# Reordered input loads and a split of the patch embeddings around the kernel spectrum

### Which function is being tuned?

```python
h = patches(x) @ W.T + b + pos_emb                      # (64, 16, 256), 768 inputs per patch
h = concat([h, txt], axis=1)                            # (64, 144, 256)
# S4 layer: a long convolution over the 64 images, one kernel of 64 lags per channel
k = irfft(spectrum(log_dt, w, B, P, C))                 # (256, 64)
u = layernorm(h)
h = h + silu(causal_conv(u, k) + u * D)
# feed-forward layer with a router: per batch the 17 best of 144 tokens go through
# attention and a GELU MLP and are scattered back, the others pass through
h = h + routed_block(layernorm(h))
```

### What does the change do?

Three things are moved. The loads: SyncE's queue now carries `s4in`, the inverse transform's table `dft` in pieces of 32 rows and one row, half of the image and half of each text chunk; ScalarE's queue carries `s4c`, the other half of the image, `wT` and the other half of each text chunk; the small rows for position and bias, `cst`, the zero part of `lags` and the store of the taps go over GpSimd's queue. The order of TensorE: three embeddings instead of two stand ahead of the sum of partial fractions, three instead of four behind it, and the idle products now wait for the fourth set of moments. The rows: four of VectorE's eight last rows go to ScalarE (three) and GpSimd (one).

```diff
-ACT_ROWS = {0: (16, 24), 1: (32, 42), 2: (0, 9), 3: (48, 56)}
-POOL_ROWS = {0: (24, 32), 1: (42, 48), 2: (9, 16), 3: (56, 64)}
-DVE_ROWS = (64, 72)
+TEXT_ORDER = (2, 3, 4, 5, 1, 6, 7, 8)
+ACT_ROWS = {0: (16, 24), 1: (32, 42), 2: (0, 9), 3: (48, 56), 4: (64, 67)}
+POOL_ROWS = {0: (24, 32), 1: (42, 48), 2: (9, 16), 3: (56, 64), 4: (67, 68)}
+DVE_ROWS = (68, 72)
...
         def _(sp):
             sp.dma_start(s4in[:, :, :], a["s4in"]).then_inc(s["s4in"], 16)
-            sp.dma_start(s4c[:, :], a["s4c"]).then_inc(s["s4in"], 16)
-            def text(c):
+            sp.wait_ge(s["zdft"], 1)
+            for lo in (0, 64):
+                sp.dma_start(dft[lo:lo + FR - 1, :], a["dft"][0:FR - 1]).then_inc(s["dft"], 16)
+                sp.dma_start(dft[lo + FR - 1:lo + FR, :], a["dft"][FR - 1:FR]).then_inc(s["dft"], 16)
+            sp.dma_start(drow[:, :], a["drow"]).then_inc(s["dft"], 16)
+            sp.dma_start(img[:, 0:KC // 2], a["img"][:, 0:KC // 2]).then_inc(s["img"], 16)
+            for c in TEXT_ORDER:
                 load_text(sp, c, 0)
-
-            sp.dma_start(wT, a["wT"]).then_inc(s["img"], 16)
-            sp.dma_start(img[:, 0:KC // 2], a["img"][:, 0:KC // 2]).then_inc(s["img"], 16)
-            for c in (2, 3):
-                text(c)
-            ones = a["drow"][:, D + S:D + S + P]
-            sp.wait_ge(s["zpos"], 1)
-            for g in range(2):
-                sp.dma_start(which[g:g + 1, 64 * g:64 * g + 64], ones[:, 0:64]).then_inc(s["pos"], 16)
-            sp.dma_start(which[2:3, :], ones).then_inc(s["pos"], 16)
-            sp.dma_start(pos_rows[0:2, :], a["pos_emb"].rearrange("(g j) d -> g (j d)", g=2)).then_inc(s["pos"], 16)
-            sp.dma_start(pos_rows[2:3, :].rearrange("o (j d) -> o j d", d=D),
-                         a["b"].rearrange("(o j d) -> o j d", o=1, j=1).to_broadcast([1, CH, D])).then_inc(s["pos"], 16)
-            for c in (4, 5):
-                text(c)
-            for lo, hi in ((0, FR), (FR, 64), (64, FQ)):
-                sp.dma_start(dft[lo:hi, :], a["dft"][0:hi - lo, :]).then_inc(s["dft"], 16)
-            sp.dma_start(drow[:, :], a["drow"]).then_inc(s["dft"], 16)
-            sp.dma_start(cst, a["cst"]).then_inc(s["dft"], 16)
-            sp.wait_ge(s["nolag"], 1)
-            sp.dma_start(lag_rows(0, S - 1), no_rows).then_inc(s["lag"], 16)
-            for c in (1, 6, 7, 8):
-                text(c)
...
-            sp.wait_ge(s["kk"], 1)
-            sp.dma_start(lag_rows(S - 1, 2 * S - 1), kk.rearrange("p (u c) -> p u c", u=NU)).then_inc(s["lag"], 16)
...
             pe.wait_ge(s["img"], 48)
-            for j in range(2):
+            for j in range(3):
                 embed(j)
...
-            for j in range(2, 6):
+            for j in range(3, 6):
                 embed(j)
...
             pe.wait_ge(s["const"], 80)
+            pe.wait_ge(s["var"], len(SETS) - 1)
             idle_products(WARM, 7)
...
         def _(act):
             fn = act.activation
+            act.dma_start(s4c[:, :], a["s4c"]).then_inc(s["s4in"], 16)
             act.dma_start(img[:, KC // 2:KC], a["img"][:, KC // 2:KC]).then_inc(s["img"], 16)
-            for c in (2, 3):
-                load_text(act, c, 1)
+            act.dma_start(wT, a["wT"]).then_inc(s["img"], 16)
...
-            for c in (4, 5):
+            for c in TEXT_ORDER[0:3]:
                 load_text(act, c, 1)
             act.wait_ge(s["er"], 1)
             fn(er2, er, ACT.Square).then_inc(s["er2"], 1)
-            for c in (1, 6, 7, 8):
+            for c in TEXT_ORDER[3:]:
                 load_text(act, c, 1)
...
+                    if n == 2:
+
+                        act.wait_ge(s["lag0"], 16)
...
+            v.memset(dft[32:64, :], 0.0).then_inc(s["zdft"], 1)
             v.memset(which[0:2, :], 0.0).then_inc(s["zpos"], 1)
...
             pool.memset(no_rows, 0.0).then_inc(s["nolag"], 1)
+            ones = a["drow"][:, D + S:D + S + P]
+            pool.wait_ge(s["zpos"], 1)
+            for g in range(2):
+                pool.dma_start(which[g:g + 1, 64 * g:64 * g + 64], ones[:, 0:64]).then_inc(s["pos"], 16)
+            pool.dma_start(which[2:3, :], ones).then_inc(s["pos"], 16)
+            pool.dma_start(pos_rows[0:2, :], a["pos_emb"].rearrange("(g j) d -> g (j d)", g=2)).then_inc(s["pos"], 16)
+            pool.dma_start(pos_rows[2:3, :].rearrange("o (j d) -> o j d", d=D),
+                           a["b"].rearrange("(o j d) -> o j d", o=1, j=1).to_broadcast([1, CH, D])).then_inc(s["pos"], 16)
+            pool.dma_start(cst, a["cst"]).then_inc(s["cst"], 16)
             pool.wait_ge(s["s4in"], 32)
...
             ins.then_inc(s["rhs"], 1)
+            pool.wait_ge(s["nolag"], 1)
+            pool.dma_start(lag_rows(0, S - 1), no_rows).then_inc(s["lag0"], 16)
...
                 if n == 1:
 
+                    pool.wait_ge(s["kk"], 1)
+                    pool.dma_start(lag_rows(S - 1, 2 * S - 1), kk.rearrange("p (u c) -> p u c", u=NU)).then_inc(s["lag"], 16)
                     pool.wait_ge(s["tix"], 1)
-                    pool.wait_ge(s["lag"], 32)
+                    pool.wait_ge(s["lag0"], 16)
+                    pool.wait_ge(s["lag"], 16)
                     pool.wait_ge(s["emb"], CH // 2)
```

More of the change, by code:

```diff
@@ L247, in build @@
         psum = ctx.enter_context(nc.psum_tensor("psum", [P, 8, 512], F32))
-        names = """const s4in rope img pos act_s4 dve x rhs q g k kk tix nolag lag emb embv var std nrm xna xnp xnv zpos er er2 vres dft
+        names = """const s4in rope img pos act_s4 dve x rhs q g k kk tix nolag lag lag0 cst zdft emb embv var std nrm xna xnp xnv zpos er er2 vres dft
             rwprod rwdot addp conv sil add wload w1load w2load wready amz mload var3 std3 rows w72 wmov idx idxp idxr ind seldg
@@ L973, in kernel_spectrum @@
                 v.wait_ge(s["dft"], 80)
+                v.wait_ge(s["cst"], 16)
                 q = [qs[:, i] for i in range(8)]
```

### What does the profiler show before the change?

How to read it: one execution, slowest core, us unless ns; L and a number is a source line. 1 busy time by engine, 2 the same in 40 slices (tenths; PEclk the granted TensorE clock), 3 DMA queues, 4 the chain that set the end, 5 groups by cost and what they waited for, 6 DMA issues and landing times.

```text
span 417.6 us, 9150 instructions
## 1 busy us (share of the span) xinstructions
PE 289.2 (69%) x3656; PEld 235.0 (56%) x3656; DVE 288.9 (69%) x909; ACT 186.5 (45%) x417; POOL 121.6 (29%) x131
## 2 busy tenths in 40 slices
PE   0047999809998000379697679698977989798890
PEld 0034877709998000368564557576766667576770
DVE  1893667963889999997167999753798367838212
ACT  1150403665777770396615705851457115620500
POOL 0760402740158750347800061200024000300303
PEclk9995999957999555595789987898999999999995
DMA  8999801930500999175940750000000000000000
GB/s 246 301 274 255 159 5 51 421 135 3 205 3 9 299 308 381 48 202 159 356 190 12 202 194 3 2 2 2 2 0 29 3 0 2 28 3 2 27 2 27
DMA packets 10835, 47.51 MB, mean 114 GB/s; under 512 B 3196, under 2 KB 6439, under 8 KB 7591
## 3 DMA queue, kind: packets, MB, share of 16 engines
q1 hardware_dynamic: 7737, 24.84, 20.7%
q10 hardware_dynamic: 944, 10.49, 8.3%
q0 software_dynamic: 2112, 11.61, 7.1%
HBM read 26.80 MB, written 21.10 MB: 115 GB/s over the span
## 4 chain that ended last, share of the span: by engine, by line
PE 40%; DVE 38%; DMA 7%; ACT 7%; issue 5%; SPq 1%; POOL 1%; DVEq 0%; ACTq 0%; POOLq 0%
PE psum L650 8%; DMA work<-in_b 7%; PE psum L639 6%; PE psum L423 6%; PE psum L484 5%; DVE work L1118 4%; DVE st L1097 3%; DVE st L1105 3%; DVE st L1054 3%; PE psum L605 2%; PE psum L570 2%; PE psum L524 2%; PE psum L525 2%; PE psum L629 2%; ACT work L793 1%
## 5 line engine op out<-in xcount | busy, mean ns | idle before, releaser
L798 ACT ACTIVATE work<-psum 128x256 f32<-128x256 f32 (+2 forms) x48 | 18.3, 385 | 69.4 <-PE psum L577 30.7
L484 PE MATMUL psum<-work 64*64 64x72 f32 x1024 | 39.7, 334 | 12.3 <-DVE work L1083 12.3
L484 PEld LDWEIGHTS psum<-work 64*64 64x64 f32 x1024 | 39.5, 213 | 12.7 <-issue 12.7
L423 PE MATMUL psum<-work 128*128 128x256 f32 x96 | 29.0, 464 | 23.1 <-DMA work<-in_img 23.1
L1508 POOL DMA_INDIRECT out_rows<-work,small x16 | 15.8, 987 | 83.5 <-DVE work L1362 79.9
L423 PEld LDWEIGHTS psum<-work 128*128 128x128 f32 x96 | 21.8, 234 | 29.1 <-DMA work<-in_img 23.1
L639 PE MATMUL psum<-h 128*128 128x272 f32 x128 | 31.5, 398 | 6.2 <-ACT h L798 6.2
L650 PE MATMUL psum<-h,work 128*128 128x272 f32 x128 | 32.5, 401 | 0.0
L639 PEld LDWEIGHTS psum<-h 128*128 128x128 f32 x128 | 23.5, 188 | 13.2 <-ACT h L798 8.3
L490 PE MATMUL psum<-vec,ident 128*64 128x72 f32 x4 | 0.7, 338 | 39.4 <-DVE vec L1126 39.4
L778 ACT ACTIVATE h<-h,vec 128x256 f32<-128x256 f32 x40 | 19.8, 590 | 18.0 <-DVE vec L1127 18.0
(11 more groups left out here) (263 smaller groups left out, 707.4 us busy)
## 6 DMA issues: line engine op xcount, KB each, us to landing
out_rows<-h SPq DMA_DIRECT2D x18, 512.0 KB, 6.4
h<-in_txt ACTq DMA_DIRECT2D x8, 512.0 KB, 20.5
h<-in_txt SPq DMA_DIRECT2D x8, 512.0 KB, 17.4
work<-in_img ACTq DMA_DIRECT2D x1, 1536.0 KB, 7.9
work<-in_img SPq DMA_DIRECT2D x1, 1536.0 KB, 21.0
h<-in_w SPq DMA_DIRECT2D x1, 1024.0 KB, 4.9
work<-in_w SPq DMA_DIRECT2D x1, 1024.0 KB, 8.8
work<-in_wT SPq DMA_DIRECT2D x1, 768.0 KB, 13.6
```

The costliest lines, as they stand in the source:

```text
L423: mm(embedded(j), img[:, k, j, :], wT[:, k, :], start=(k == 0), stop=False)
L484: ins = mm(o, toep[h, ch // UCH % UHELD, :, ch % UCH], xn[h, :, ch], start=True, stop=True)
L798: fn(dst, src, func).then_inc(s["eva"], 1)
```

### How fast was the old version?

| | before |
|---|---|
| time, median of 3 runs | 421.33 us (416.16 to 426.81) |
| the profiled execution: its own time, its span | 419.66 us, 417.6 us |
| TensorE busy | 289.2 us (69%) |
| VectorE busy | 288.9 us (69%) |
| ScalarE busy | 186.5 us (45%) |
| GpSimd busy | 121.6 us (29%) |
| moved by DMA | 47.51 MB, mean 114 GB/s |
| queue q1 (SyncE), all of the span | 7737 packets, 24.84 MB |
| queue q10 (ScalarE), all of the span | 944 packets, 10.49 MB |

### Did it help?

Faster: a run takes 2.9% less time than it did.

| | before | after |
|---|---|---|
| time, median of 10 runs | 422.98 us (416.16 to 426.81) | 407.15 us (405.29 to 411.65) |
| ratio, 95% interval | | 0.9706 (0.9646 to 0.9766) |
| the profiled execution: span | 417.6 us | 402.6 us |

The change makes the kernel faster by about 3%: 15.8 us by the medians, 12.4 us by the ratio (2.94% of 422.98), with 9.9 to 15.0 us as its interval. The ratio is taken from the fast runs of each kernel alone and the medians from all ten, so the two give different sizes.

A forecast was written before the change was run, and what follows sets the result against it. Up to the convolution one chain, held by the bias row landing at 34 us, was taken to bound the kernel. A gain of 14 us less 5 for idle products left 9 to 10, giving 411.5 us, range 403 to 419.

The forecast's parts named there:

- Image, weights and tables in at about 16 us: Opening loads: image, weights and tables (4 MB), ahead of the text, are in after about 16 us at 274 GB/s.
- Three embeddings to 30, the sum to 34 instead of 45: Opening on TensorE: three embeddings, the first at slow pace, end near 30 us; the 3.7 us sum near 34, not 45.
- The last embedding at 55 instead of 69, 14 us: End of the embeddings: taps stand behind three embeddings instead of four, so the last ends near 55 us, not 69.
- Everything after follows by the same amount: From the last embedding on: the estimated 14 us are all on the path; after the convolution nothing changes.
- The idle products give 5 us back: Before the convolution: idle products start only at the fourth moments, take perhaps 15 to 16 us, 5 more than 10.8.
- The rows taken from VectorE gain nothing: Last rows before the convolution: moving them off VectorE gains nothing, because the idle products take 5 us more than before.
- the 9 to 10 that were forecast: Net gain in us at the convolution's start: 14 from the last embedding less 5 for the idle products.
- The forecast's strongest objection: Opening: weights in ScalarE's queue or GpSimd's issues delay the first sum by 14 us; kernel takes 426 us; slower 0.06.

### Why was the prediction right, and where a step was not?

The prediction gave 411.5 us in a range of 403 to 419; 407.15 us was measured. The forecast started from 421.33 us, the median of three runs of the kernel before; over ten it is 422.98. **The main cause is the wait for the bias row.** It was issued at 5.56 us on SyncE's queue behind weights, image and text, and landed at 34 us, so that TensorE, which had the image at 23.12, stood still for 6.3 us behind its first embedding. The second embedding then took 5.4 us for its 12 matmuls, at a granted clock of 0.51 (0.50 is the lower level, 1.2 GHz), where the third took 2.79 us at 1.00. In the timeline of the kernel before:

```profile
34.07 1.22 PE L426 MATMUL psum<-work 3*128 3x256 f32 x2 [6.25 <-DMA work<-in_b]
...
35.21 5.47 PE L423 MATMUL psum<-work 128*128 128x256 f32 x12
```

With the five small transfers for position and bias moved alone to GpSimd's queue, and everything else as before, the last embedding ended 7.1 us earlier and the kernel took 413.26 us against 423.01. Sent ahead of the large loads on SyncE's own queue, they let the last embedding end 8.5 us earlier, and the kernel took 412.81 us. The wait was thus worth 7.1 to 8.5 of the 16.3 us that the whole change gains up to the last embedding, the largest part. The first embedding could not close before the bias row, so that an earlier image alone would have gained nothing; this follows from the chain of waits and was not run.

What held the row back is read from the two queues' packets. From 23 to 28 us of the kernel before, q1 (SyncE) and q10 (ScalarE) moved:

```profile
DMA packets 207, 1.41 MB, mean 282 GB/s; under 512 B 34, under 2 KB 35, under 8 KB 35
...
q10 hardware_dynamic: 104, 0.71, 51.2%
q1 hardware_dynamic: 103, 0.70, 50.4%
```

In this stretch the two queues moved as many packets as each other, and from 28 to 34 us it was 139 and 142. It was not so all the time: from 14 to 23 us q1 moved 196 and q10 122. So a small row behind large loads waited for them, and in such stretches for about as many packets of the other queue. The Trainium skill ("DMA: Bandwidth & Descriptors", section "Queues, rings and completion order") says that a DMA engine goes round robin between its queues at packet boundaries; the stretch from 23 to 28 us agrees, 104 packets against 103. The same page ("Rules for kernel authors") says that spreading transfers over issuing engines adds no bandwidth, since all share the same 16 DMA engines. No run here tests that: the small rows, with which the kernel took 412.81 us on SyncE's queue and 413.26 us on GpSimd's, are only some 25 KB.

Point by point:

- *Image, weights and tables in at about 16 us.* Measured 18.24. The rate was better than taken (306 GB/s, not 274), but at 18.2 us that is 5.6 MB and not the 4 MB that were counted. By then SyncE's queue had moved 2.44 MB and ScalarE's 3.10, each some 0.7 MB more than its part of image, weights and tables: both had begun on text before the last of the image was in.
- *Three embeddings to 30, the sum to 34 instead of 45.* Measured 30.11 and 33.81. That is in part luck: the image came 2.2 us later than forecast, and the three embeddings took 11.9 us instead of 14.
- *The last embedding at 55 instead of 69, 14 us.* Measured 52.75, 16.3 us. **The step that failed is its reason**, that the taps gain because they stand behind three embeddings instead of four. TensorE's work from the image to the last embedding is one unbroken row, and a change of order inside it adds nothing: with two and four embeddings around the sum the kernel took 407.80 us. An embedding that is moved ahead of the sum makes the sum later by as much as it brings the taps nearer to it. The estimate came out close because its two entries belong together: 11 us at the sum with one embedding more ahead of it. What the prediction left out as a term of its own is the pace: before, the second embedding took 5.4 us and the seventh 4.47 us for 12 matmuls, and after both took 2.79. The seventh alone gives 1.7 of the 2.3 us by which the last embedding was earlier than forecast.
- *Everything after follows by the same amount.* The fourth moments came 19.05 us earlier, not 16.3, so 2.75 us more were gained behind the last embedding. Of these, 2.5 are one VectorE operation of the third moments, 2.75 us before and 0.26 after (last section). That was not foreseen.
- *The idle products give 5 us back.* Measured 4.6: 15.4 us between the moments and the convolution instead of 10.8. Without the wait of the idle products for the moments the kernel took 401.62 us, 5.5 us less than with it, and the convolution's groups were no slower for it: 2.78 us to the first at a granted clock of 0.50, against 2.81 at 1.00.
- *The rows taken from VectorE gain nothing.* So it was, but only because the idle products hid it: without their wait the convolution began 9.7 us behind the moments instead of 10.8, and the last rows took 1.58 us (ScalarE, three rows) instead of 2.69 (VectorE, eight). This 1.1 us is read from the traces; the rows were not moved alone.

At the convolution's start this is 16.3 and 2.75 us less 4.6, or 14.4 us, against the 9 to 10 that were forecast; both errors lay on the same side. Beyond the small rows, the kernel after gains 9.2 us up to its last embedding over the kernel with the small rows moved alone to GpSimd's queue (52.75 against 61.95): 6.5 us because the image lands at 18.24 instead of 24.72, and 2.7 us because the first and the seventh embedding took 4.42 and 2.79 us instead of 5.46 and 4.47. The wait of the idle products takes 4.6 of this back. That the new order of the large loads brings the image forward is read from the traces; it was not run alone.

The forecast's strongest objection, that weights or GpSimd's issues would delay the first sum, did not come: GpSimd's five transfers for position and bias were issued by 4.4 us.

### What carries over to other kernels?

Look for the smallest transfer that the first long piece of work needs, and at what is queued ahead of it: here some 25 KB of position and bias rows kept TensorE 7.1 to 8.5 us back (423 us fell to 413 when they alone were moved), and the head of the queue that they were in was as good for them as another queue. Where an engine works through an unbroken row, changing the order inside it gains nothing; only its start, its gaps and its pace count. A wait ahead of filler work is worth a look at both ends, at what the filler delays and at whether the work behind it is any faster for it; here the wait cost 5.5 us and the work behind the filler was no faster.

### What did the runs show of the hardware that was not expected?

**VectorE beside GpSimd.** In the kernel before, the third moments ran just as GpSimd ended its gathers and began to normalise rows:

```profile
72.87 0.99 POOL L1438 DMA_INDIRECT work<-lags,small  x1 [0.30 <-issue]
...
73.21 0.62 DVE L933 TENSOR_TENSOR vec<-st 128x16 f32<-128x16 f32 x1
73.86 2.75 DVE L934 SCALAR_TENSOR_TENSOR vec<-vec 128x16 f32<-128x16 f32 x1
73.90 3.27 POOL L1452 TENSOR_SCALAR work<-h,vec 128x256 f32<-128x256 f32 x6
```

The operation takes 0.17 us in the first moments. It took 2.76 us with the small rows sent first on SyncE's queue, where GpSimd's rows also followed within 0.04 us. It took 0.34 us with the small rows on GpSimd's queue and 0.26 us in the kernel after, where it was through before those rows began:

```profile
57.16 0.26 DVE L918 SCALAR_TENSOR_TENSOR vec<-vec 128x16 f32<-128x16 f32 x1
57.45 0.23 DVE L919 TENSOR_TENSOR vec<-vec 128x16 f32<-128x16 f32 x1
57.49 7.18 POOL L1452 TENSOR_SCALAR work<-h,vec 128x256 f32<-128x256 f32 x13
```

So 2.5 us of the gain hang on a meeting that no part of the change was meant to move. Meeting GpSimd's rows is not enough for it: in the fourth moments of both kernels the same operation ran beside such rows in 0.34 us. The Trainium skill ("SBUF — State Buffer", section "SBUF: two separate sides") says that a VectorE operation with two inputs in SBUF and a GpSimd operation that reads SBUF exclude each other for a whole instruction. That fits the kind of stall and the 0.34 us; the 2.75 us are the length of five of GpSimd's six rows of 0.55 us, not of one. No run took this meeting apart, and why it lasted so long stays open.

**The pace of TensorE.** After the 12 short matmuls that make the taps, the next embedding took 4.43 to 4.47 us in the kernel before and in four variants of the two kernels, and 2.79 us in the kernel after, although one of the variants has the same order of work. The granted clock in that embedding was 0.61 to 0.62 in the five (a mix of the two levels, 1.2 and 2.4 GHz) and 1.00 in the kernel after; ahead of it TensorE had run the short matmuls at 1.00 in all six. What decided it is not shown. The first embedding behind an idle TensorE took 4.42 to 5.49 us with 1.00 in the records of all six, so that the recorded clock does not account for its pace. A difference of 1 to 3 us between two kernels in this stage can come from these two embeddings alone.
